# Delta rule on all four 64x64 quadrants, with the turned product moved to the step's end

## What was changed

Banks 6 and 7 become one pair. Gram and k times state (and the state update) each write units 0 and 1 to one bank of the pair and units 2 and 3 to the other; units 2 and 3 are sent to the opposite half of the partitions, and the state update sends them back. Their instructions then go round all four quadrants. The order of the scalars of units 2 and 3 is swapped once, ahead of the loop. Gram waits for the turned k on ScalarE, and k times state for the gram's eviction. The mask part and the q part of the decays are issued apart, the mask part earlier. The turned product is made at the end of the step ahead of the one whose Horner products use it. The state's decay stays on GpSimd.

```diff
-        self.bank = [whole.enter_context(nc.psum_tensor(f"bank{i}", [P, 512], F32)) for i in range(8)]
+        self.pair = whole.enter_context(nc.psum_tensor("pair", [P, 2, 512], F32))
+        self.bank = [whole.enter_context(nc.psum_tensor(f"bank{i}", [P, 512], F32)) for i in range(6)]
+        self.bank += [self.pair[:, i, :] for i in range(2)]
...
+            for t, n, i in SWAPS:
+                for hf in range(2):
+                    src, dst = slice(hf * C, (hf + 1) * C), slice((1 - hf) * C, (2 - hf) * C)
+                    last = mm(b[i][dst, 0:n * U // 2].rearrange("p (k u) -> p k u", u=U // 2), s.c("eye2")[src, :],
+                              t[src, 0:n, U // 2:U], start=True, stop=True)
+                last.then_inc(swap_mm, 1)
+            pe.wait_ge(swapped, len(SWAPS))
...
-        arg_p, gram_p, inv_p, ks_bank, su_p, w_p, o_p, x_bank = s.bank
-        ks_p = ks_bank[:, :].rearrange("p (u w c) -> p u w c", u=U, w=2)
-        y_p = ks_bank
+        arg_p, inv_p, kg_bank, w_bank, o_p, x_bank = s.bank[0:6]
+        kk = s.pair[:, :, :].rearrange("p b (u i w) -> p (b u) i w", i=2, w=2 * C)
+        ks_p = kk[:, :, 0, :].rearrange("p u (w c) -> p u w c", w=2)
+        gram_p = kk[:, :, 1, :].rearrange("p u (w c) -> p u w c", w=2)
+        y_p = kk[:, :, 0, :]
+        w_p, qt_p = w_bank[:, 0:U * C], w_bank[:, U * C:2 * U * C]
         x_p = x_bank[:, :].rearrange("p (m a t) -> p m a t", m=2, a=SB)
-        kg_p = su_p[:, U * DV:2 * U * DV].rearrange("p (u w) -> p u w", u=U)
+        su_p = ks_p[:, :, 0, :]
+        kg_p = kg_bank[:, 0:U * DV].rearrange("p (u w) -> p u w", u=U)
...
-            def quads(out, lhsT, rhs, start=True, stop=True):
+            def product(out, lhsT, rhs):
 
                 for i in range(U):
                     for rows in halves:
-                        last = mm(out[rows, i * C:(i + 1) * C], lhsT[rows, i, :], rhs[rows, i, :], start=start, stop=stop)
+                        last = mm(out[rows, i * C:(i + 1) * C], lhsT[rows, i, :], rhs[rows, i, :], start=True, stop=True)
                 return last
 
+            def on_four(one):
+
+                for i in range(U // 2):
+                    for unit in (i, i + U // 2):
+                        for m in range(2):
+                            last = one(unit, halves[m], halves[m if unit < U // 2 else 1 - m])
+                return last
+
             def back_ks(n, g, c, slot):
 
                 pe.wait_ge(ktd, n)
+                pe.wait_ge(mad, n + LAG)
                 if c == 1:
                     pe.wait_ge(xd, g + 1)
                 if c > 0:
                     stood(std, g * (CB - 1) + c)
                 else:
                     stood(kgd, g * (CB - 1))
-                for i in range(U):
-                    for rows in halves:
-                        if c == 0:
-                            last = mm(ks_p[rows, i, 1, :], kq[rows, slot, i, :], s.c("eye2")[rows, :], start=True, stop=True)
-                        else:
-                            last = mm(ks_p[rows, i, :, :].rearrange("p w c -> p (w c)"), kq[rows, slot, i, :],
-                                      st_eye[c % 2][rows, i, :, :].rearrange("p w c -> p (w c)"), start=True, stop=True)
-                last.then_inc(ksp, 1)
+
+                def one(i, rows, dst):
+                    if c == 0:
+                        return mm(ks_p[dst, i, 1, :], kq[rows, slot, i, :], s.c("eye2")[rows, :], start=True, stop=True)
+                    return mm(ks_p[dst, i, :, :].rearrange("p w c -> p (w c)"), kq[rows, slot, i, :],
+                              st_eye[c % 2][rows, i, :, :].rearrange("p w c -> p (w c)"), start=True, stop=True)
+
+                on_four(one).then_inc(ksp, 1)
 
             def turn_qt(h, group, slot):
                 if slot % CB in (0, CB // 2):
                     pe.wait_ge(d_in[slot % CB // (CB // 2)], group * D_IN + D_IN)
                 stood(invd, h)
-                quads(inv_p, ma[:, slot, :, 0, :], dd[:, slot % CB, :, 1, :]).then_inc(qtp, 1)
-
-            def early_gram(e, slot):
-
-                if not (isinstance(e, int) and e == 0):
+                product(qt_p, ma[:, slot, :, 0, :], dd[:, slot % CB, :, 1, :]).then_inc(qtp, 1)
+
+            def early_gram(e, slot, back):
+
+                if back:
+                    pe.wait_ge(ktd, e - LAG + 1)
+                elif not (isinstance(e, int) and e == 0):
                     pe.wait_ge(mad, e)
                 stood(rotd, e + 1)
                 q = RING + slot % 2
-                for i in range(U):
-                    for rows in halves:
-                        last = mm(gram_p[rows, i * P:(i + 1) * P], kq[rows, slot, i, :], kq[rows, slot:q + 1:q - slot, i, :],
-                                  start=True, stop=True)
-                last.then_inc(gramd, 1)
+
+                def one(i, rows, dst):
+                    return mm(gram_p[dst, i, :, :].rearrange("p w c -> p (w c)"), kq[rows, slot, i, :], kq[rows, slot:q + 1:q - slot, i, :],
+                              start=True, stop=True)
+
+                on_four(one).then_inc(gramd, 1)
 
             def back_w(n, g, c):
 
@@ -952,12 +983,12 @@
                 else:
                     stood(rd, g * (CB - 1) + c)
                 rhs = vh[:, 0, :].unsqueeze(1).broadcast_to([P, U, DV]) if c == 0 else r
-                quads(w_p, inv[c % 2], rhs).then_inc(wp, 1)
+                product(w_p, inv[c % 2], rhs).then_inc(wp, 1)
 
             def horner(wait, h, term, done):
 
                 stood(wait, h + 1)
-                quads(inv_p, qt, term).then_inc(done, 1)
+                product(inv_p, qt, term).then_inc(done, 1)
 
             def back_o(n, c, slot):
 
@@ -969,16 +1000,8 @@
                     last = mm(o_p[hi, c * C:(c + 1) * C], u[:, i, :], ma[:, slot, i, 1, :], start=(i == 0), stop=(i == U - 1))
                 last.then_inc(op, 1)
 
-            def back_s(n, g, c):
-                pe.wait_ge(ktd, n + 1)
-                stood(u2d, g * (CB - 1) + c + 1)
-                quads(su_p, kt, u2).then_inc(sup, 1)
-
-            def decays(e, group, c):
...
+            def mask_args(e):
+
                 if not (isinstance(e, int) and e == 0):
                     pe.wait_ge(dkd, e)
                     pe.wait_ge(dqd, e)
@@ -986,52 +1009,73 @@
                 for rows in halves:
                     mm(arg_p[rows, 0:U * C], identb[rows, :], hide[rows, :, :].rearrange("p u c -> p (u c)"), start=True, stop=False)
                 for rows in halves:
-                    mm(arg_p[rows, 0:U * C], s.c("later")[rows, :], gm[rows, :, :].rearrange("p u c -> p (u c)"), start=False, stop=True)
+                    last = mm(arg_p[rows, 0:U * C], s.c("later")[rows, :], gm[rows, :, :].rearrange("p u c -> p (u c)"), start=False, stop=True)
+                last.then_inc(gmr, 1)
+
+            def q_args(e, group, c):
+
+                for part in range(2):
+                    if c == PART[part].start:
+                        stood(qlog_in[part], group * QLOG_IN + QLOG_IN)
                 for rows in halves:
                     last = mm(arg_p[rows, U * C:2 * U * C], pick[rows, :], qlog[rows, c, :, :].rearrange("p u t -> p (u t)"), start=True, stop=True)
                 last.then_inc(argd, 1)
+
+            def back_s(n, g, c):
+
+                pe.wait_ge(ktd, n + 1)
+                stood(u2d, g * (CB - 1) + c + 1)
+
+                def one(i, dst, rows):
+                    return mm(ks_p[dst, i, 0, :], kt[rows, i, :], u2[rows, i, :], start=True, stop=True)
+
+                on_four(one).then_inc(sup, 1)
 
             def back_y(g):
                 if not (isinstance(g, int) and g < 0):
                     pe.wait_ge(wo_in, g * 32 + 32)
                 pe.wait_ge(ktd, (g + 1) * CB + (1 if not isinstance(g, int) or g < H * B - 1 else 0))
+                pe.wait_ge(mad, (g + 1) * CB + (1 + LAG if not isinstance(g, int) or g < H * B - 1 else LAG))
+                if not isinstance(g, int) or g < H * B - 1:
+                    pe.wait_ge(std, (g + 1) * (CB - 1) + 1)
                 pe.wait_ge(ogd, g + 2)
                 for i in range(TB):
-                    last = mm(y_p[:, i * P:(i + 1) * P], og[:, i * P:(i + 1) * P], wo[:, :], start=True, stop=True)
+                    last = mm(y_p[:, i, :], og[:, i * P:(i + 1) * P], wo[:, :], start=True, stop=True)
                 last.then_inc(yp, 1)
 
-            def iteration(g, par, c, back, horners=True, grams=True):
+            def iteration(g, par, c, back, horners=True, turns=True, grams=True):
 
                 n = g * CB + c
                 e, h = n + LAG, n + 1
                 slot = par * CB + c
-                hslot, eslot = (slot + 1) % RING, (slot + LAG) % RING
-                hgroup = g + (c + 1) // CB
+                hslot, tslot, eslot = (slot + 1) % RING, (slot + 2) % RING, (slot + LAG) % RING
+                term = dd[:, hslot % CB, :, 0, :]
                 if back:
```

(65 more changed lines are left out.)

## The computation

```
def step(S, inp):
    q_t, k_t, v_t, b_g, b_beta = inp
    S = S * jnp.exp(b_g)[..., None, None]
    kv = jnp.einsum('mbhk,mbhkv->mbhv', k_t, S)
    dv = (v_t[None] - kv) * b_beta[..., None]
    S = S + k_t[..., :, None] * dv[..., None, :]
    o_t = jnp.einsum('mbhk,mbhkv->mbhv', q_t, S)
    return (S, o_t)
S0 = jnp.zeros((M, B, H, DK, DV), jnp.float32)
_, ys = jax.lax.scan(step, S0, (qt, kt, vt, gt, bt))
mode_w = jax.nn.softmax(mode_logits, axis=-1)
o = jnp.einsum('tmbhv,hm->bthv', ys, mode_w)
gate = jax.nn.sigmoid((x @ Wg).reshape(B, T, H, DV))
o = o * gate
return o.reshape(B, T, H * DV) @ Wo
```

## Baseline

| | before |
|---|---|
| time, median of 3 | 3198.32 us |
| profiled execution, time and span | 3212.55 us, 3210.7 us |
| mean granted TensorE clock | 0.915 |
| TensorE busy | 2507.1 us (78%) |
| VectorE busy | 1798.7 us (56%) |
| ScalarE busy | 1107.0 us (34%) |
| GpSimd busy | 1610.7 us (50%) |

### One profiled run, no edit

One profiled execution on the slowest core, in us unless ns is written; L12 is line 12 of the kernel. 1 busy time (PEld: TensorE's weight loads), 2 busy tenths in 40 slices (PEclk: granted clock), 3 DMA queues, 4 the chain that ended last, 5 costly groups with the idle time before them and its releaser, 6 DMA issues. The chain is left out here.

```text
span 3210.7 us, 115208 instructions
## 1 busy us (share of the span) xinstructions
PE 2507.1 (78%) x42835; PEld 2101.1 (65%) x42835; DVE 1798.7 (56%) x4528; ACT 1107.0 (34%) x3771; POOL 1610.7 (50%) x1719
## 2 busy tenths in 40 slices
PE   4834788888888888888888888888422489799997
PEld 2313677877877878788887887888312378655554
DVE  5632556656656656656656656656665556633333
ACT  2741333333333333333333333333212246522222
POOL 0207777777777777777777677777200035300000
PEclk7965999999999999999999999999766799889999
DMA  1373333233243243243233243232100000000000
GB/s 46 146 216 78 60 67 71 58 65 73 60 66 72 62 70 67 59 67 72 60 66 72 53 72 73 53 52 41 21 0 0 15 0 0 20 11 20 10 20 13
DMA packets 565620, 172.50 MB, mean 54 GB/s; under 512 B 479392, under 2 KB 540480, under 8 KB 564544
## 3 DMA queue, kind: packets, MB, share of 16 engines
q1 hardware_dynamic: 425664, 156.43, 21.5%
q10 hardware_dynamic: 139392, 8.67, 3.3%
HBM read 107.83 MB, written 57.15 MB: 51 GB/s over the span
## 5 line engine op out<-in xcount | busy, mean ns | idle before, releaser
L1138 POOL TENSOR_TENSOR t<-qk,tab 128x512 f32<-128x512 f32 x544 | 678.7, 1269 | 7.8 <-DMA qk<-qk_d 7.8
L1057 ACT ACTIVATE u<-bank,modew 128x64 f32<-128x64 f32 x1024 | 238.1, 314 | 516.0 <-DVE u L1214 416.8
L908 PE MATMUL bank<-s,qt 64*64 64x64 f32 x8224 | 358.4, 222 | 66.3 <-issue 51.4
L1145 POOL TENSOR_TENSOR kq<-t 128x512 f32<-128x512 f32 x272 | 344.9, 1268 | 108.3 <-PE bank L943 75.3
L908 PEld LDWEIGHTS bank<-s,qt 64*64 64x64 f32 x8224 | 303.7, 136 | 104.7 <-issue 83.6
L943 PE MATMUL bank<-kq 64*64 64x128 f32 x4336 | 326.2, 287 | 42.4 <-issue 28.3
L1067 ACT ACTIVATE dk<-bank,lnb 128x64 f32<-128x64 f32 x1088 | 254.3, 326 | 151.4 <-PE bank L991 83.1
L943 PEld LDWEIGHTS bank<-kq 64*64 64x64 f32 x4336 | 266.5, 144 | 54.9 <-issue 54.1
L1049 ACT ACTIVATE kt<-bank 128x256 f32<-128x256 f32 x256 | 98.3, 384 | 543.9 <-DVE bank L1194 474.3
L1157 POOL TENSOR_TENSOR qg<-kq,dq 128x256 f32<-128x256 f32 x271 | 196.7, 726 | 161.8 <-ACT dq L1070 62.6
L1218 DVE TENSOR_TENSOR s<-bank,dd 128x256 f32<-128x256 f32 x514 | 216.2, 421 | 107.9 <-PE bank L908 105.7
(11 more groups left out here) (351 smaller groups left out, 5427.6 us busy)
## 6 DMA issues: line engine op xcount, KB each, us to landing
d_img<-xblk SPq DMA_DIRECT2D x33, 512.0 KB, 2.6
tab<-tab_d SPq DMA_DIRECT2D x128, 128.0 KB, 3.4
qk<-qk_d SPq DMA_DIRECT2D x128, 128.0 KB, 2.8
qk<-qk_d SPq DMA_DIRECT2D x256, 64.0 KB, 2.4
dd<-d_img SPq DMA_DIRECT2D x396, 32.0 KB, 2.5
tab_d<-proj_tab SPq DMA_DIRECT2D x32, 384.0 KB, 6.7
mblk<-m_img SPq DMA_DIRECT2D x33, 256.0 KB, 2.7
qk_d<-proj_qn SPq DMA_DIRECT2D x32, 256.0 KB, 2.0
```

The source lines that it names most:

```text
L908: last = mm(out[rows, i * C:(i + 1) * C], lhsT[rows, i, :], rhs[rows, i, :], start=start, stop=stop)
L1057: last = A(u[:, i, :], w_p[:, i * C:(i + 1) * C], ACT.Copy, scale=s.modew[:, bass.ds(head, 1), i:i + 1].rearrange("p o u -> p (o u)"))
L1138: last = TTT(dst[:, :, :, :], qk[:, :, part, t].unsqueeze(2).broadcast_to([P, 2, U, C]), tab[:, part, :, t].unsqueeze(1).broadcast_to([P, ...
L1145: TTT(kq[:, slot:q + 1:q - slot, :, :], t1[:, :, :, :], t2[:, :, :, :], ALU.add).then_inc(rotd, 1)
```

## Timing with the edit

Change in run time: +4.8%.

The changed kernel took 3355.02 us (median of 4 runs, 3349.44 to 3369.41) against 3198.22 us (median of 4): the ratio is 1.048, with a 95% interval from 1.0424 to 1.0536. It is slower by 157 us where 3083 us were forecast. The profiled execution took 3349.44 us, its span is 3347.6 us.

What follows compares the result with a forecast made beforehand. TensorE was taken to set the pace, with 6.1 us of work in a mean step of 7.5 us. A gain of 0.45 us per step over 264 steps, 120 us, less 5 us for swaps, gave 3083 us, between 2990 and 3180.

Steps and rivals of the forecast that it cites:

- TensorE's sum drops by 0.8 us a step on four quadrants: k-state and gram products in each step: 0.47 us each instead of about 0.89, TensorE's sum from 6.1 to about 5.2 us.
- the 0 to 0.2 us that were given: State update in each step: already runs at the four-quadrant rate, so it gains nothing to 0.2 us.
- A clean step ends near 5.8 us: An undisturbed step of the loop, 6.12 us before: ends near 5.8 us, 0.3 us less.
- GpSimd's 5.76 us: GpSimd's work in most steps: rotation, kq, decayed q, the state's decay and masks, 5.76 us in all.
- the chain k times state, r, w, u2, state update, state: Loop through one step, with kg also in it: took 5.1 us in the undisturbed step before the change.
- The earlier demand for dd gives back under 0.1 us a step: Turned product at the step's end: asks for the dd transfer earlier, which gives back under 0.1 us.
- Slack on TensorE absorbs 0.2 us of the stalls: Stalls in a step: the new slack on TensorE absorbs perhaps 0.2 us of them.
- The swaps ahead of the loop, 5 us: Swaps ahead of the loop: cost 5 us, taken off the 120 us gain.
- The rival: New waits of gram, k-state and turned product form a chain of over 7.6 us: 3240 us; slower by over 1%: 0.10.

## Looking back

### Why the prediction was wrong

**The main cause.** The kernel got 4.8% slower, and half of that is one wait that the new order of the work made. The turned product of the inverse was moved to the end of the step ahead, where it stands in TensorE's queue in front of the next step's k times state. In every group of eight steps it asks there for blocks of the inverse that come by DMA (`dd`), before they have landed: 1.6 us earlier than before, while the transfer is issued no earlier. TensorE stood 3.7 us each time (121.5 us in 33 waits, against 52.8 us in 26 before), and the state's own chain stood with it, where before it went on under the wait. Of the 3.9 us by which a group of steps grew (60.4 to 64.3 us), 3.2 us were in the step with this wait and the one behind it. With these transfers left out of both kernels, the changed one took 3240.5 us and the one before 3163.6 us: the gap fell from 157 to 77 us. The other half lies in the steps themselves and ahead of the loop: the new state is ready no earlier, and the next step starts later behind it (both below). With the new order alone, on two quadrants, the kernel took 3427.3 us, 6.7% more than before, so within the new order the four quadrants win part back. In the old order they cost time too: 3306.3 us, 2.85% more. Neither half of the change was a gain by itself.

**"TensorE's sum drops by 0.8 us a step on four quadrants": right.** K times state and gram now hold TensorE 0.46 us each instead of some 0.9, and the 64-column state update 0.33 instead of 0.46 us, inside the 0 to 0.2 us that were given. Four quadrants did work side by side.

**"A clean step ends near 5.8 us": wrong, and here the gain was lost.** Step 1 of a group is such a step: its median went from 6.12 to 6.54 us. The prediction let GpSimd's 5.76 us and the chain k times state, r, w, u2, state update, state bound the step, and mentioned that gram now waits for the turned k without putting that wait into the chain. It belongs there, since VectorE evicts gram before it makes u2. Gram started 2.16 us into the median step instead of 1.34, u2 0.47 and the state update 0.42 us later, and the new state came at 5.63 us in both kernels (in the mean 5.78 before, 5.74 after), though k times state and gram had each become some 0.4 us shorter. The wait alone, added to the kernel before with nothing else changed, made it 1.7% slower (3269.6 against 3215.9 us); four quadrants in the old order, where TensorE waited 58.7 us in 1000 for the turned k, made it 2.85% slower (3306.3 against 3217.0 us). Part of gram's delay in the changed kernel is the order's: with the new order on two quadrants and no such wait it starts at 1.88 us, behind a Horner product and the masks. The page "PSUM — Partial Sum Buffer" of the Trainium skill, in "PSUM bank collisions raise a hardware error", says that two engines must not be in one bank and one quadrant of 32 partitions at once, reads and different addresses included. That is what the wait is for, since ScalarE reads the k times state out of the bank that gram writes. No run here shows such a collision.

**"The earlier demand for dd gives back under 0.1 us a step": wrong by a factor of four and more.** The prediction took the 26 us in 1000 of the waits before and let them grow a little. Steps 6 and 7 of a group grew by 3.2 us, 0.4 us per step. Three things were missed: the demand came 1.6 us earlier while the transfer was issued no earlier; k times state now stood behind it, so nothing was done under the wait; and behind it the clock fell. The granted clock was 0.54 on average in the 7 us around and behind one such wait, mostly 1.2 GHz. Time at half clock (1.2 GHz) in the loop of 256 steps rose from 99 to 253 us, and steps 6 and 7 together had some in all 31 groups (6.8 us a group), before in 17 of them (2.4 us a group in the mean of all 31). The page "TensorE: Matmul & The Clock Gate" of the Trainium skill, in "HAM oscillation — how this bites in real kernels", describes a loop where the engine falls back to the lower clock at each wait for a DMA. The trace agrees: the wait for dd came in every group, 3.7 us in the mean, and the lower clock with it. With the transfers left out the loop had 126 us at half clock, so about half of the 253 us goes with them.

**"Slack on TensorE absorbs 0.2 us of the stalls": not seen.** The new order ends with the last Horner product, the inverse on VectorE, the turned product and the next k times state in a row, so a state that is ready waits behind them. From the new state to the next k times state the median was 1.44 us, against 1.01 before; it was 1.47 with the new order on two quadrants and 1.13 with four quadrants in the old order, so this part is the order's. In one undisturbed step 1 the state was ready after 4.91 us instead of 5.12, and yet the step took 6.43 us instead of 6.12.

**The swaps ahead of the loop, 5 us: about right.** They hold TensorE for 4.7 us, and the last projection product behind them starts at 218.2 to 218.7 us in the four traces with swaps and at 212.2 to 214.5 us in the four without. The prediction gave nothing to the rest of what lies ahead of the loop. In all 13 us were lost by the first product with Wo: it started at 354.8 us before, at 359.6 us with four quadrants and swaps in the old order, at 366.0 us with the new order and no swaps, and at 368.2 us in the changed kernel. So most of the 13 us is the new order; which of its parts makes it was not tried.

**The rival.** The prediction's way to a slower kernel, "a chain of over 7.6 us with the stalls on it", was in part the right kind of loss, with 3240 us named for it and a chance of 0.10. The mean step was 8.06 us. Of the waits that it named, TensorE shows gram's for the turned k (11.4 us in 1000) and the turned product's for the inverse (16.3 us), and none of k times state for the gram's eviction. The largest one, for dd (54.8 us), it did not name.

**What stays open.** Of the 77 us that remain without the transfers, 11 us lie ahead of the loop. For the rest the traces show a state that is ready no earlier (5.79 us into the step against 5.81 in the mean of steps 1 to 6) and a next step that starts later (7.40 against 7.15), so gram's late start and the row at the step's end; no run parts the two within the new order: an attempt to take gram off the path, with w ahead of it, only moved the wait to the state update and took 3406 us. The two halves of the change don't add up either (2.85% and 6.7% alone, 4.8% together): in the new order gram starts at 1.88 us even on two quadrants, so four quadrants with their wait move it by 0.3 us there, against 0.9 us in the old order. That this is the whole reason is not shown.

### What to carry to other kernels

Before work on one engine is made shorter, ask what its new place waits for and what stands behind it in the same queue: an instruction that needs a DMA must not stand in front of the chain that sets the pace. When two products are made to share PSUM banks, every reader of the one becomes a wait of the other; write these waits into the chain, with the evictions in between, before any gain is booked. That TensorE was the busiest engine, 78% of the span, did not mean that 0.8 us less of it would shorten a step of 7.5 us.

### What the hardware showed that was not expected

The time at the lower clock did not follow the waits for dd alone. With four quadrants in the old order these waits were short (15.4 us in 1000), and yet the loop had 205 us at half clock against 99 before; TensorE was busy 71% of the span against 78%. But with nothing changed except that gram waits for the turned k, TensorE was busy 76% of the span, and the loop had only 34 us at half clock. What made the clock fall in the one and not in the other, and how much time that took, was not worked out.

The state update of 16 instructions with 64 columns took 0.33 us on four quadrants (1531.02 to 1531.35 us in the changed kernel's step 1) against 0.46 on two, so these instructions were not limited by their issue on two quadrants.
